# A graph network on one core: index copies, a mask and one mean change place

## Chip, cores and metric

One core of a Trainium2 chip runs the whole program in one launch. The metric is the device time of one execution in microseconds (us); the time given for a kernel is the median of its runs. Engines are named as in the profile: PE (TensorE, matrix products and transposes), DVE (VectorE), ACT (ScalarE), POOL (GpSimd, which here mostly issues indirect DMAs) and SP (SyncE, which issues the plain DMAs).

## What is computed

Four pre-norm layers of a graph network on x of 100000 nodes x 64 features with 50000 edges, sorted by destination. With `ln` the layer normalization:

```python
h = relu(ln(x)); x = x + spmm(spmm(h))                 # msgs = edge_weight * h[src], summed by dst, twice
h = relu(ln(x)); x = x + GCN(h, W, b)                  # degree-normed sum of (h @ W)[row] and self loops
h = relu(ln(x)); x = x + MLP2(h + segment_sum(h[src])) # GIN, two 64x64 layers
h = relu(ln(x)); m = MLP(cat(h[src], h[dst], edge_attr)); x = x + MLP(cat(h, segment_sum(m, dst)))
```

## The kernel before

Edges lie in 128 partitions of 392 columns. A unit is 14 columns of all partitions (128 x 14 x 64 values), so there are 28 units, two of them (b = 0, 1) in a step and 14 steps. Nodes are worked dense, 56 units of 128 x 14 nodes, two "lanes" at a time. An indirect DMA moves one row of 64 values for each partition, so a unit takes 14 gathers or 14 scatters, each issued by POOL with a column of 128 indices. The tile with the indices of the next gathers is `isl[b]`, that with the indices of the next scatters `osl[b]`. Each stage has its own program for each engine, in a fixed order written by hand, with semaphores between them (`after.wait_ge` on POOL, `own.wait` and `dve.wait_ge` on DVE); a few stages are written out for their first and last steps and loop (`Fori`) over the rest.

- Preparation. SP loads edges, weights and biases and clears the tables in memory; DVE works out keys, run counts and node numbers (`dstc_i` at L1826). DVE then centres the weights and biases of two layers (L1867 to L1882) in the tiles `cc`, raises `s_bias`, and with PE's answer finishes the keys and raises `s_prep`. POOL waits for `s_bias`, builds the mask `pick` (L915, L917), waits for `s_prep` and gathers the rows of the first two units.
- First hop (`hop0`). For each unit DVE compares the keys (PE spreads them, ACT counts them), normalizes the gathered rows and scales them with the edge weight; PE merges rows of equal destination; ACT copies the sums to `acc[b]`; DVE writes the place of each sum to `k0_i`. POOL copies that unit's part of `k0_i` to `osl[b]` and the next step's part of `dstc_i` to `isl[b]`, then issues 14 scatter-adds into `hop`, two at a time behind the landing of the two before, with the next step's 14 gathers between them. SP stores each unit's gathered rows to `xu` and copies x in 25 pieces. POOL waits for that store before it gathers over the rows.
- Second hop. Runs over `hop` and scatter-adds to `xu`; here DVE writes `osl` itself.
- Passes. A pass of DVE's, PE's and ACT's program (`one_pass`) works on two dense units of two layers and, with k = 0 or k = 1, on a source step: POOL gathers rows of the two halves b = 0, 1 of that step. With k = 0 DVE takes the mean of the gathered rows (`source_mean`, L2182), subtracts it (`source_centre`, L2189, which raises `centred` and so releases POOL's next gathers into that half), and goes on to a running sum. With k = 1 it adds gathered rows to loaded ones (`source_sum`, L2165, raises `ga_free`) and goes on with a product. There are 14 passes with k = 0, two without a source step, and 14 with k = 1, of which the last three have no dense work.
- Last stage. POOL gathers a step's rows (`t_gather`) and scatters another step's results to `out` (`t_scatter`); DVE's program is `last_pass`. POOL copies `ptr_i` to `isl[b]` and `out_idx` to `osl[b]` before them.

DVE's order in a pass, where the change touches it:

```python
if k == 0:
    source_mean(own, i, 1)      # top of the pass
...
dense_add(l, "x3", 0)
if k == 0:
    source_centre(own, i, 0, first)
dense_centre(own, j, 0)
```

Of the kernel before, what the change touches and what calls it, by code (L numbers as in the profile page):

```python
# [5 lines left out]
P = 128  # L6
N = 100000
E = 50000
D = 64
# [5 lines left out]
G = 14  # L15
# [30 lines left out]
class Signal:  # L46
# [20 lines left out]
    def check(self, key):  # L67

        order = [*self.early, *self.keys, *self.keys, *self.late] if self.early else self.keys
        assert order[self.raised % len(order)] == key, (key, order, self.raised)  # L70
        self.raised += 1

# [85 lines left out]
def gnn(nc, x, src, dst, edge_attr, edge_weight, W1g, b1g, W2a, b2a, W2b, b2b, mW1, mb1, mW2, mb2, uW1, ub1,  # L158
        uW2, ub2, out):
    ctx = ExitStack()  # L160
    with ctx:
# [77 lines left out]
        xin, hin, xw, h, vt, ga = (pair(n, unit) for n in ("xin", "hin", "xw", "h", "vt", "ga"))  # L239
# [22 lines left out]
        first_sq = pair("first_sq", unit)  # L262
# [27 lines left out]
        norm_s = {"l1": [full_tile[:, :, :] for full_tile in first_sq], "l2": [ccu[q][1] for q in range(2)],  # L290
# [7 lines left out]
        bias_f = cc[0][:, :, :].rearrange("p g d -> p (g d)")[:, 0:4 * 512].rearrange("p (k c) -> p k c", k=4)  # L298
        bias_part = cc[1][:, :, :].rearrange("p g d -> p (g d)")[:, 0:2 * 512].bitcast(BF16).rearrange("p (k c) -> p k c", k=4)
# [71 lines left out]
        s_prep = sem("dve_prep_done")  # L371

# [472 lines left out]
        def _(pool):  # L845
# [18 lines left out]
            for j in range(2):  # L864
# [5 lines left out]
                           allow_small_or_imprecise_dtypes=True).then_inc(s_rowno, 1)  # L870
            nodes_max = pool.to_reg(N - 1)
# [36 lines left out]
            def gather(o, table, idx, s, columns=range(G)):  # L908
                for g in columns:
# [4 lines left out]
            after.wait_ge(s_bias, 1)  # L914
            nc.gpsimd.memset(pick[:, :, :], 1.0).then_inc(s_pick, 1)  # L915
            after.wait_ge(s_pick, 1)
            nc.gpsimd.affine_select(out=pick[:, :, :], in_=pick[:, :, :], pattern=[[-1, G], [0, P]], base=0,  # L917
                                    channel_multiplier=1, compare_op=ALU.is_equal, fill=0.0).then_inc(s_pick, 1)
            after.wait_ge(s_prep, 1)
# [37 lines left out]
            base += 4 * STEPS - 2  # L957
# [37 lines left out]
            for k, f in enumerate(sp_):  # L995
# [7 lines left out]
                def body(i, first):  # L1003
                    for b in B2K:
# [7 lines left out]
                        after.wait_ge(s_slot, base + 2 * i + b + 1)  # L1012
# [16 lines left out]
            def t_gather(i, slots, first=False):  # L1029
# [7 lines left out]
            def t_scatter(i, slots, first=False):  # L1037
                for b in B2K:
# [4 lines left out]
                    slot_copy(osl[b][:, :], out_idx[:, bass.ds(tcol(i, b), G)])  # L1043
                    after.wait_ge(s_slot, base + slots + b + 1)
# [7 lines left out]
            t_gather(0, 0, True)  # L1052
            t_gather(1, 2)
            t_gather(2, 4)
            t_scatter(0, 6, True)
            t_gather(3, 8)
            with pool.Fori(2, STEPS - 2) as i:
                t_scatter(i - 1, 4 * i + 2)
                t_gather(i + 2, 4 * i + 4)
            for i in (STEPS - 3, STEPS - 2, STEPS - 1):  # L1060
                t_scatter(i, 2 * STEPS + 2 * i)
# [12 lines left out]
        def _(pe):  # L1074
# [257 lines left out]

            passes(pe, one_pass, 0, 0)
# [132 lines left out]
        def _(act):  # L1466
# [31 lines left out]
            def hop0(i, first):  # L1498
                f = hops[0]
                for b in B2K:  # L1500
                    for g in range(G):
# [8 lines left out]
                    ln_squares(f, i, [b], "l", xc)  # L1510
                    ln_stds(f, i, [b], "l")
# [224 lines left out]
        def _(dve):  # L1736
# [89 lines left out]
            link(V.tensor_copy(dstc_i[:, :], tmp[:, :]))  # L1826
            link(V.tensor_scalar(flag[:, :], dst_f[:, :], F, None, ALU.is_equal))
# [39 lines left out]
            dve.wait_ge(s_weights, WEIGHTS * 16)  # L1867
            for t, n in ((wg[:, :], 2), (w2b[:, :], 2), (bias_f[:, BG, 0:HB * C], HB), (bias_f[:, B2, 0:HB * C], HB)):
                by_node = t.rearrange("p (r c) -> p r c", c=C)
                mean, own_part = by_node[:, :, D:C], by_node[:, :, 0:D]  # L1870
                link(V.tensor_reduce(by_node[:, :, D], own_part, X, ALU.add))
                link(V.tensor_scalar(by_node[:, :, D], by_node[:, :, D], 1.0 / D, None, ALU.mult))
                link(V.scalar_tensor_tensor(own_part, mean.broadcast_to([P, n, D]), -1.0, own_part, ALU.mult, ALU.add))
            for p in range(3):
                link(V.tensor_copy(bias_part, bias_f))
                if p == 0:
                    link(V.tensor_scalar(bias[:, :, :], bias_part, ident[:, 0:1], None, ALU.mult))
                else:
                    link(V.scalar_tensor_tensor(bias[:, :, :], bias_part, ident[:, p:p + 1], bias[:, :, :], ALU.mult, ALU.add))
                if p < 2:  # L1880
                    link(V.tensor_tensor(bias_f, bias_f, bias_part, ALU.subtract))
            dve.sem_inc(s_bias, 1)  # L1882
# [79 lines left out]

            own = Own(dve, hops[0].dve)

            def hop0(i, first):
                f = hops[0]
                own.step(i)
                for b in B2K:
# [6 lines left out]
                    for j, columns in enumerate(HALF):  # L1975
                        dve.wait_ge(*f.picked.at(i, ("k", b, j)))
# [5 lines left out]
                    layer_norm(own, f, i, "l", [b], {b: full(ga[b])}, {b: full(us[b])},  # L1982
                               {b: [(f.got[b], 16 * G * (i + 1))]},
                               scale=lambda q: wt[:, bass.ds(ecol(i, q), G)],
                               final=lambda q, ins: f.rows.raise_by(ins, ("m", q)), centre={b: full(xc[b])})
# [27 lines left out]
                    own.wait(own.did(V.tensor_tensor(k0_i[:, at], k0, spare0[:, :], ALU.add)))  # L2013
# [3 lines left out]
            steps(dve, STEPS, hop0)  # L2017
# [220 lines left out]
            def one_pass(k, i, first, j, l, between=None):  # L2238
# [8 lines left out]
                if k == 0:  # L2247
                    source_mean(own, i, 1)
# [69 lines left out]

            def last_pass(i, first=False, more_steps=True):
# [8 lines left out]
                agg_at = {}  # L2328
# [39 lines left out]
                if more_steps:  # L2368
# [14 lines left out]
                    for b in B2K:  # L2383
                        own.wait(tt.rows.at(j, ("us", b)))
# [119 lines left out]
                else:  # L2504
                    for b in B2K:
                        dve.wait_ge(*tt.taken.at(i, ("u1", b)))
                        tt.o_ready.raise_now(dve, ("o", b))

            def first_step():
# [71 lines left out]
                for b in B2K:  # L2581
                    own.wait(tt.rows.at(0, ("us", b)))
# [66 lines left out]
```

## Time and profile before

| what | value |
|---|---|
| median of 3 runs | 5040.37 us (5039.02 to 5042.32) |
| the profiled execution | 5035.89 us, of which the span from first to last instruction is 5034.2 us |
| busy, of the span | PE 72%, POOL 67%, DVE 60%, PE's weight loads 58%, ACT 40% |
| PE's mean granted clock | 0.757 of full speed |
| indirect DMAs issued by POOL | 1568 gathers and 1176 scatters of the stages' units |
| moved by DMA | 424.52 MB in 323987 packets |

Busy shares are averages over stages with different limits. Times in the rows below are from the start of the span in us; a row of a timeline gives start, duration, engine, line, operation, what it writes and reads, and in brackets how long the engine had been idle and what ended that. A row of busy times gives the stretch, its length, the busy us of PE, PE's weight loads, DVE, ACT and POOL (instructions in brackets), PE's granted clock, the share of the DMA engines' time and GB/s. A line's own view gives its instructions (least, median and longest duration in ns, first and last start) and then the idle time before them with the number of waits. The trace names a tile by what lay there first: `cc` for `pick`, `src_i` for `k0_i`, `map_idx` for the index of k = 0.

### The profile page before, as it was taken

How to read it: one execution, taken by the hardware profiler on the slowest of the kernel's cores; microseconds unless marked ns; L12 is line 12 of the kernel's file. 1: busy time of each engine (PE TensorE's matmuls, PEld its weight loads, DVE VectorE, ACT ScalarE, POOL GpSimd, SP SyncE). 2: the span in 40 equal slices, each digit the busy share in tenths (PEclk: the TensorE clock that was granted, in tenths of full speed). 3: DMA queues.
4: the chain of work that ended last, by engine and by line, in shares of the span. 5: the costliest groups of instructions: out<-in, count | busy, mean ns of one | idle time of the engine just before them, and what ended most of it. 6: DMA issues, size and time to landing. Idle time of an engine off the chain costs nothing.

```text
span 5034.2 us, 70499 instructions
## 1 busy us (share of the span) xinstructions
PE 3610.3 (72%) x18706; PEld 2899.4 (58%) x18706; DVE 2999.8 (60%) x7177; ACT 2008.6 (40%) x5132; POOL 3381.9 (67%) x2949
## 2 busy tenths in 40 slices
PE   4766666666469999956566667878754987888884
PEld 2544344344269999944444545666643776667663
DVE  6444344344245555546677765888865776667671
ACT  3443443443301111124444444555532554545552
POOL 4777777777668888865545533656565677777764
PEclk8766766766655555568778878989886998989996
DMA  6233323322234444423222322444443323232320
GB/s 202 45 54 55 51 47 55 55 44 47 38 59 71 69 72 66 56 62 97 89 88 88 100 93 72 156 136 147 144 153 111 104 79 112 71 112 79 104 73 20
DMA packets 323987, 424.52 MB, mean 84 GB/s; under 512 B 207631, under 2 KB 225525, under 8 KB 323380
## 3 DMA queue, kind: packets, MB, share of 16 engines
q1 hardware_dynamic: 147908, 335.87, 19.1%
q0 software_dynamic: 176000, 87.72, 14.5%
q8 instruction: 35, 0.57, 0.0%
q14 instruction: 44, 0.36, 0.0%
HBM read 245.53 MB, written 212.59 MB: 91 GB/s over the span
## 4 chain that ended last, share of the span: by engine, by line
POOL 46%; issue 25%; DMA 10%; PE 7%; DVE 6%; ACT 1%; POOLq 1%; DVEq 0%; SPq 0%; ACTq 0%
POOL ga L910 25%; POOL out_x L1046 8%; POOL hop L947 7%; DMA hop<-acc,osl 6%; POOL xu L983 4%; PE mm L1086 2%; DMA xu<-acc,osl 2%; PE tp L1241 1%; PE tp L1228 1%; DVE xin L1938 1%; DMA ga<-table,isl 1%; DVE wide L2080 1%; POOL isl L906 1%; PE mm L1105 1%; PE mm L1079 1%
## 5 line engine op out<-in xcount | busy, mean ns | idle before, releaser
L910 POOL DMA_INDIRECT ga<-table,isl x784 | 809.3, 1032 | 271.3 <-issue 231.0
L947 POOL DMA_INDIRECT hop<-acc,osl x392 | 635.3, 1621 | 177.5 <-issue 130.1
L983 POOL DMA_INDIRECT xu<-acc,osl x392 | 620.2, 1582 | 141.4 <-issue 99.4
L1176 PE MATMUL tp<-us,wide 128*128 128x64 f32 x1568 | 341.0, 422 | 351.2 <-DVE us L1922 351.2
L1176 PEld LDWEIGHTS tp<-us,wide 128*128 128x128 f32 x1568 | 336.6, 332 | 357.7 <-issue 357.7
L1046 POOL DMA_INDIRECT out_x<-acc,osl x392 | 437.4, 1116 | 133.9 <-issue 114.7
L910 POOL DMA_INDIRECT ga<-xu,isl x392 | 404.4, 1032 | 139.0 <-issue 118.0
L1228 PE MATMUL tp<-us,wide 128*128 128x64 f32 x1568 | 416.8, 422 | 105.5 <-DVE wide L2080 104.7
L910 POOL DMA_INDIRECT ga<-in_x,isl x392 | 393.1, 1003 | 119.8 <-issue 98.1
L1191 PE MATMUL tp<-xw,cc 128*128 128x394 f32 x784 | 399.8, 605 | 95.0 <-ACT found L1509 94.7
L1079 PE MATMUL mm<-ident,wide 128*128 128x128 f32 x1176 | 211.4, 340 | 338.0 <-DVE wide L2138 228.6
L1228 PEld LDWEIGHTS tp<-us,wide 128*128 128x128 f32 x1568 | 380.1, 332 | 110.1 <-issue 81.7
L1241 PE MATMUL tp<-acc,wide 128*128 128x64 f32 x1560 | 423.4, 427 | 0.8
L1079 PEld LDWEIGHTS mm<-ident,wide 128*128 128x128 f32 x1176 | 173.8, 178 | 380.0 <-DVE wide L2138 252.0
L1537 ACT ACTIVATE acc<-tp,h 128x64 f32<-128x64 f32 x392 | 101.6, 310 | 709.8 <-PE tp L1241 576.2
L1901 DVE TENSOR_REDUCE st<-ga 128x14 f32<-128x896 f32 x28 | 30.4, 1085 | 594.6 <-DMA ga<-in_x,isl 594.6
L1241 PEld LDWEIGHTS tp<-acc,wide 128*128 128x128 f32 x1560 | 372.0, 329 | 20.6 <-ACT acc L1537 5.8
L1191 PEld LDWEIGHTS tp<-xw,cc 128*128 128x128 f32 x784 | 138.4, 215 | 341.6 <-ACT found L1509 319.6
L1938 DVE SCALAR_TENSOR_TENSOR acc<-acc,same,h 128x64 f32<-128x64 f32 x782 | 222.1, 284 | 94.0 <-DVE acc L1938 11.8
L1505 ACT ACTIVATE hin<-tp,xw 128x391 bf16<-128x391 f32 x392 | 232.9, 594 | 26.0 <-PE tp L1191 25.3
L1564 ACT COPY cc<-mm 128x896 f32<-128x896 f32 x168 | 151.2, 900 | 197.3 <-PE mm L1079 197.3
L1507 ACT ACTIVATE hin<-tp,hin 128x391 bf16<-128x391 f32 x392 | 229.6, 586 | 0.0
(368 smaller groups left out, 8738.8 us busy)
## 6 DMA issues: line engine op xcount, KB each, us to landing
wide<-xu SPq DMA_DIRECT2D x84, 448.0 KB, 4.0
zx<-key_rows SPq DMA_DIRECT2D x28, 896.0 KB, 4.6
out_x<-wide SPq DMA_DIRECT2D x56, 448.0 KB, 3.7
table<-acc SPq DMA_DIRECT2D x56, 448.0 KB, 2.6
xin<-xs SPq DMA_DIRECT2D x56, 448.0 KB
wide<-table SPq DMA_DIRECT2D x56, 448.0 KB
xu<-in_x SPq DMA_DIRECT2D x25, 1000.0 KB
hop<-zeros SPq DMA_DIRECT2D x1, 12544.0 KB, 35.7
```

Source lines behind the costliest of these rows:

```text
L910: nc.gpsimd.indirect_dma_start(o[:, g, :], None, table, bass.IndirectOffsetOnAxis(idx[:, g:g + 1], 0)).then_inc(s, 16)
L947: nc.gpsimd.indirect_dma_start(hop, bass.IndirectOffsetOnAxis(osl[b][:, g:g + 1], 0), acc[b][:, g, :], None, bounds_check=hop_max, oob_is_ ...
L983: nc.gpsimd.indirect_dma_start(xu, bass.IndirectOffsetOnAxis(osl[b][:, g:g + 1], 0), acc[b][:, g, :], None, bounds_check=all_max, oob_is_e ...
L1046: nc.gpsimd.indirect_dma_start(out, bass.IndirectOffsetOnAxis(osl[b][:, g:g + 1], 0), acc[b][:, g, :], None, bounds_check=nodes_max, oob_i ...
L1079: t = nc.tensor.transpose(o[0:w, j * P:j * P + P], blk, ident[:, :])
L1176: t = nc.tensor.matmul(o[:, g * D:g * D + D], equal[b][:, c, (g % 2) * P:(g % 2) * P + P], us[b][:, c, :], start=n == 0, stop=n == 1)
L1191: f.key_row.raise_by(nc.tensor.matmul(tp[1][:, at:at + KEYS], reach[:, g * P:g * P + P], key_steps, start=True, stop=True), ("g", b, g))
L1228: t = nc.tensor.matmul(o, equal_run[:, 2 * q + n, mine:mine + P], us[b][:, 2 * q + n, :], start=n == 0, stop=alone and n == 1)
L1241: t = nc.tensor.matmul(o, equal_run[:, c, 2 * P + mine:3 * P + mine], passed[:, c, :], start=False, stop=n == 1)
L1505: nc.scalar.activation(sign_out[:, 2 * (g % 2), 0:EC], tp[1][:, at + 3:at + KEYS], ACT.Sign, bias=key_high[:, column], scale=-1.0, accum_o ...
L1507: nc.scalar.activation(sign_out[:, 2 * (g % 2) + 1, 0:EC], tp[1][:, at + 3:at + KEYS], ACT.Sign, bias=key_low[:, column], scale=-1.0, accu ...
L1938: ins = V.scalar_tensor_tensor(o(g), prev, factor[:, bass.ds(col + g, 1)], msg(g), ALU.mult, ALU.add)
```

## The change

Work changes engine and place; what is computed stays the same.

- Preparation: `pick` is built at POOL's start. A new semaphore `s_node`, raised behind `dstc_i`, is what POOL's first gathers wait for. The centring of weights becomes a function that DVE calls after the first step of the first hop; its bias tiles move from `cc` to `xf` (the former `xin` and `first_sq` in one), and PE waits for `s_bias` before the passes. In the first unit the row statistics come before the key comparison on DVE and ACT.
- First hop: DVE writes the places straight to `osl[b]` and copies `dstc_i` to `isl[b]`. For that it waits that the scatters of two units before have landed. POOL's two copies and its wait for them go.
- Passes with k = 0: `source_mean` of half 1 moves from the top of the pass to behind `source_centre` of half 0.
- Passes with k = 1: POOL gathers half 1 first, then half 0.
- Last stage: DVE copies `ptr_i` to `isl[b]` and `out_idx` to `osl[b]`; POOL keeps only the first step's copies. DVE's last but one pass is written out of the loop.

```diff
@@ preparation, POOL and DVE
+            nc.gpsimd.memset(pick[:, :, :], 1.0).then_inc(s_pick, 1)
...
-            after.wait_ge(s_bias, 1)
-            nc.gpsimd.memset(pick[:, :, :], 1.0).then_inc(s_pick, 1)
...
-            after.wait_ge(s_prep, 1)
+            after.wait_ge(s_node, 1)
...
             link(V.tensor_copy(dstc_i[:, :], tmp[:, :]))
+            dve.sem_inc(s_node, 1)
...
-            dve.wait_ge(s_weights, WEIGHTS * 16)
-            for t, n in ((wg[:, :], 2), (w2b[:, :], 2), (bias_f[:, BG, 0:HB * C], HB), (bias_f[:, B2, 0:HB * C], HB)):
...
+            hop0(0, True)
+            centre_weights()
+            with dve.Fori(1, STEPS - 1) as i:
+                hop0(i, False)
+            hop0(STEPS - 1, False)
@@ first hop, POOL
                     after.wait_ge(s_index, 2 * i + b + 1)
-                    slot_copy(osl[b][:, :], k0_i[:, bass.ds(ecol(i, b), G)])
                     if more_steps:
-                        slot_copy(isl[b][:, :], dstc_i[:, bass.ds(ecol(i + 1, b), G)])
                         after.wait_ge(s_kept[b], 16 * (i + 1))
-                    after.wait_ge(s_slot, base + 4 * i + 2 * b + 2 if more_steps else base + 4 * i + b + 1)
@@ first hop, DVE
+                    if more_steps:
+                        next_in = own.did(V.tensor_copy(isl[b][:, :], dstc_i[:, bass.ds(ecol(i + 1, b), G)]))
...
-                    own.wait(own.did(V.tensor_tensor(k0_i[:, at], k0, spare0[:, :], ALU.add)))
+                    if not first:
+                        dve.wait_ge(f.added, 16 * G * (2 * i + b - 1))
+                        dve.sem_inc(s_passed, 1)
+                    own.wait(own.did(V.tensor_tensor(osl[b][:, :], k0, spare0[:, :], ALU.add)))
+                    if more_steps:
+                        own.wait(next_in)
@@ passes
-                    for b in B2K:
+                    for n, b in enumerate(B2K if k == 0 else B2K[::-1]):
...
-                if k == 0:
-                    source_mean(own, i, 1)
...
                     source_centre(own, i, 0, first)
+                    source_mean(own, i, 1)
@@ last stage, POOL
-                    slot_copy(isl[b][:, :], ptr_i[:, bass.ds(tcol(i, b), G)])
-                    after.wait_ge(s_slot, base + slots + b + 1)
+                    if first:
+                        slot_copy(isl[b][:, :], ptr_i[:, bass.ds(tcol(i, b), G)])
+                        after.wait_ge(s_slot, base + b + 1)
...
-                    slot_copy(osl[b][:, :], out_idx[:, bass.ds(tcol(i, b), G)])
-                    after.wait_ge(s_slot, base + slots + b + 1)
@@ last stage, DVE
+            def next_slots(n, b):
+                n = 0 if isinstance(n, int) and n == STEPS else n
+                return V.tensor_copy(isl[b][:, :], ptr_i[:, bass.ds(tcol(n, b), G)])
...
+                            out_slot[b] = own.did(V.tensor_copy(osl[b][:, :], out_idx[:, bass.ds(tcol(i, b), G)]))
...
-                        own.wait(tt.rows.at(j, ("us", b)))
+                        next_in = own.did(next_slots(j + 1, b))
+                        own.wait(tt.rows.at(j, ("us", b)), next_in)
                         tt.ga_free.raise_now(dve, ("g", b))
```

## Rows read from the trace of the kernel before

**Rows 1.** The page, chain of work that ended last, shares by engine.
```profile
POOL 46%; issue 25%; DMA 10%; PE 7%; DVE 6%; ACT 1%; POOLq 1%; DVEq 0%; SPq 0%; ACTq 0%
```

**Rows 2.** Busy times: length, engines (instructions), clock, DMA; first hop, k=0, last stage.
```profile
111.12:1418.00 1306.88, 800.58 (x2993) 543.29 (x2992) 535.29 (x1649) 521.01 (x1971) 1010.52 (x810) 0.68 0.30 48
...
2178.00:2996.00 818.00, 500.68 (x2689) 382.11 (x2689) 551.36 (x969) 359.59 (x759) 422.23 (x422) 0.80 0.29 91
...
3823.00:5034.20 1211.20, 963.98 (x6144) 778.81 (x6144) 788.90 (x1616) 589.45 (x1088) 854.99 (x843) 0.89 0.28 86
```

**Rows 3.** Timeline of POOL, preparation to the first scatter.
```profile
56.26 1.58 POOL L915 MEMSET cc<- 14x1792 f32 x1 [49.19 <-DVEq L1882]
...
60.57 1.16 POOL L910 DMA_INDIRECT ga<-in_x,isl  x1 [0.66 <-POOL isl L906]
...
91.15 1.86 POOL L910 DMA_INDIRECT ga<-in_x,isl  x1 [0.30 <-issue]
...
111.12 1.64 POOL L947 DMA_INDIRECT hop<-acc,osl  x1 [0.88 <-POOL isl L906]
```

**Rows 4.** Timeline of DVE, preparation and the first unit's rows.
```profile
24.27 0.36 DVE L1826 CAST dstc_i<-tmp 128x392 int32<-128x392 f32 x1
...
37.42 0.29 DVE L1871 TENSOR_REDUCE wg<-wg 128x2 f32<-128x128 f32 x1 [0.15 <-DVE mt L1864]
...
53.79 2.35 DVE L1879 SCALAR_TENSOR_TENSOR bias<-cc,ident,bias 128x2048 bf16<-128x2048 bf16 x1
...
91.10 1.09 DVE L1904 SCALAR_TENSOR_TENSOR xc<-st,ga 128x896 f32<-128x896 f32 x1
```

**Rows 5.** Timeline of POOL, the start of a unit in the first hop.
```profile
202.42 0.20 POOL L906 COPY osl<-src_i 128x14 int32 x1
...
203.78 1.63 POOL L947 DMA_INDIRECT hop<-acc,osl  x1 [1.02 <-issue]
```

**Rows 6.** k=0: L2189's and L2182's own view, timelines of POOL and DVE.
```profile
L2189 DVE SCALAR_TENSOR_TENSOR xc<-st,ga x25: 1081/1084/1124, 2296.4 to 2995.9; 128x896 f32<-128x896 f32 x25
...
  DMA ga<-xu,isl: 144.9, 14
...
2355.32 0.80 POOL L906 COPY isl<-map_idx 128x14 int32 x1 [17.40 <-DVE xc L2189]
...
2396.85 1.08 DVE L2182 TENSOR_REDUCE st<-ga 128x14 f32<-128x896 f32 x1 [9.59 <-DMA ga<-xu,isl]
```

**Rows 7.** k=1: L2165's own view, all passes, then the eleven of the loop.
```profile
  DMA ga<-table,isl: 62.9, 13
...
L2165 DVE TENSOR_TENSOR us<-hin,ga x22: 1081/1088/1094, 3180.9 to 3697.3; 128x896 f32<-128x896 f32 x22
...
  DMA ga<-table,isl: 39.4, 11
```

**Rows 8.** Last stage: timelines of POOL (one step) and DVE (two early steps).
```profile
4449.25 0.20 POOL L906 COPY osl<-out_idx 128x14 int32 x1
4450.34 1.03 POOL L1046 DMA_INDIRECT out_x<-acc,osl  x1 [0.88 <-POOL osl L906]
...
4530.59 0.20 POOL L906 COPY osl<-out_idx 128x14 int32 x1
...
4038.53 2.07 DVE L1901 TENSOR_REDUCE st<-wide 128x14 f32<-128x896 f32 x2
...
4112.54 2.07 DVE L1901 TENSOR_REDUCE st<-wide 128x14 f32<-128x896 f32 x2
```

**Rows 9.** SP's timeline in preparation, and the list of DMA issues.
```profile
31.19 27.89 SPq L633 DMA_DIRECT2D hop<-zeros  x1
...
attr_sorted<-in_edge_attr SPq DMA_DIRECT2D x1, 6250.0 KB, 23.8
```

**Rows 10.** Timelines of POOL: a unit boundary of the second hop; unit 26.
```profile
1719.74 1.56 POOL L983 DMA_INDIRECT xu<-acc,osl  x1 [0.30 <-ACT acc L1537]
...
1329.30 1.63 POOL L947 DMA_INDIRECT hop<-acc,osl  x1 [0.28 <-POOL osl L906]
```

More of the change, by code:

```diff
@@ L71, in check, with repeat @@
         self.raised += 1
+    def repeat(self):
+        self.raised -= len(self.keys)
     def raise_by(self, instruction, key):
@@ L238, in gnn @@
         unit = [P, G, D]
-        xin, hin, xw, h, vt, ga = (pair(n, unit) for n in ("xin", "hin", "xw", "h", "vt", "ga"))
+        hin, xw, h, vt, ga = (pair(n, unit) for n in ("hin", "xw", "h", "vt", "ga"))
+        xf = sb("xf", [P, 4, G, D])
+        xin, first_sq = [xf[:, b] for b in range(2)], [xf[:, 2 + b] for b in range(2)]
         zx = sb("zx", [P, 4, G, D])
@@ L289, in gnn @@
         lane_v, lane_z = [ccu[q][2] for q in range(2)], zz
-        norm_s = {"l1": [full_tile[:, :, :] for full_tile in first_sq], "l2": [ccu[q][1] for q in range(2)],
+        norm_s = {"l1": first_sq, "l2": [ccu[q][1] for q in range(2)],
                   "l3": [ccu[q][1] for q in range(2)]}
@@ L870, in _ @@
                            allow_small_or_imprecise_dtypes=True).then_inc(s_rowno, 1)
+            nc.gpsimd.memset(pick[:, :, :], 1.0).then_inc(s_pick, 1)
+            after.wait_ge(s_pick, 1)
+            nc.gpsimd.affine_select(out=pick[:, :, :], in_=pick[:, :, :], pattern=[[-1, G], [0, P]], base=0,
+                                    channel_multiplier=1, compare_op=ALU.is_equal, fill=0.0).then_inc(s_pick, 1)
             nodes_max = pool.to_reg(N - 1)
@@ L1011, in body @@
                         slot_copy(isl[b][:, :], index[:, bass.ds(ecol(i, b), G)])
-                        after.wait_ge(s_slot, base + 2 * i + b + 1)
+                        after.wait_ge(s_slot, base + 2 * i + n + 1)
                         gather(ga[b], table, isl[b], f.got[b])
@@ L1026, in _, with t_gather @@
                 after.wait_ge(s_fixed, 32 * (k + 1))
-            def t_gather(i, slots, first=False):
+            def t_gather(i, first=False):
                 for b in B2K:
@@ L1331, in one_pass @@
                 dense_first(j, 0)
+            pe.wait_ge(s_bias, 1)
             passes(pe, one_pass, 0, 0)
@@ L1500, in hop0 @@
                 for b in B2K:
+                    if first and b == 0:
+                        ln_squares(f, i, [b], "l", xc)
+                        ln_stds(f, i, [b], "l")
                     for g in range(G):
@@ L1509, in hop0 @@
                         f.counted.raise_by(nc.scalar.copy(found3[b][:, g, :], tp[1][:, at:at + 3]), ("g", b, g))
-                    ln_squares(f, i, [b], "l", xc)
-                    ln_stds(f, i, [b], "l")
+                    if not (first and b == 0):
+                        ln_squares(f, i, [b], "l", xc)
+                        ln_stds(f, i, [b], "l")
                     act.wait_ge(*f.merged.at(i, ("m", b)))
@@ L1967, in hop0 @@
                 own.step(i)
+                more_steps = not (isinstance(i, int) and i == STEPS - 1)
                 for b in B2K:
@@ L1975, in hop0 @@
                     for j, columns in enumerate(HALF):
+                        if first and b == 0 and j == 0:
+                            scaled_rows(f, i, b)
                         dve.wait_ge(*f.picked.at(i, ("k", b, j)))
@@ L1981, in hop0 @@
                     compare(own, f, i, b, True)
[L1982 to L1985, printed above, removed]
+                    if not (first and b == 0):
+                        scaled_rows(f, i, b)
+                    if more_steps:
+                        next_in = own.did(V.tensor_copy(isl[b][:, :], dstc_i[:, bass.ds(ecol(i + 1, b), G)]))
                     dve.wait_ge(*f.counted.at(i, ("g", b, G - 1)))
@@ L2506, in last_pass @@
                         dve.wait_ge(*tt.taken.at(i, ("u1", b)))
+                        own.wait(out_slot[b])
                         tt.o_ready.raise_now(dve, ("o", b))
@@ L2581, in first_step @@
                 for b in B2K:
-                    own.wait(tt.rows.at(0, ("us", b)))
+                    next_in = own.did(next_slots(1, b))
+                    own.wait(tt.rows.at(0, ("us", b)), next_in)
                     tt.ga_free.raise_now(dve, ("g", b))
@@ L2610, in _ @@
             last_pass(0, first=True)
-            with dve.Fori(1, STEPS - 1) as i:
+            with dve.Fori(1, STEPS - 2) as i:
                 last_pass(i)
+            for signal in (tt.rows, tt.taken, tt.variance, tt.centred, tt.gx_free, tt.in_free, tt.ga_free):
+                signal.repeat()
+            last_pass(STEPS - 2)
             last_pass(STEPS - 1, more_steps=False)
```

68 lines of the change are left out of this document (36 added, 32 removed).

## Prediction

> **What bounds the kernel now.** I read the page first. GpSimd (POOL) carries 46% of the chain that ended last and "issue" 25% [rows 1]; neither says in which stage, so I read the busy times by stretch next. POOL is busy 1010 of 1307 us in the first hop and 855 of 1211 us in the last stage. In the source passes of k=0 no engine is busy for even seven tenths (POOL 422, DVE 551, PE 501 of 818 us) [rows 2]. So the first hop and the last stage should be POOL issuing indirect DMAs back to back, and the passes a loop of waits.
>
> The timelines show this. In preparation POOL does its second piece of work at 56.26, after 49.19 us of waiting for the last of DVE's centring of weights, gathers from 60.57, and scatters first at 111.12 [rows 3]. DVE had the node numbers as integers at 24.27 + 0.36 = 24.63, and centring the weights takes it from 37.42 to 53.79 + 2.35 = 56.14, that is 18.7 us [rows 4]. In the first hop's loop one POOL instruction follows another at 0.30 us, but at a unit's end come two copies and a gap of 1.02 us: from the first copy at 202.42 to the scatter at 203.78 are 1.36 us [rows 5]. In the passes of k=0 DVE waits 144.9 us in 14 waits at L2182, the mean of the gathered rows, for POOL's gathers, while POOL waited 17.40 us for DVE's centring before it could start them [rows 6]. In those of k=1 it waits 62.9 us in 13 waits at L2165, the sum with the gathered rows, 39.4 us of it in the 11 passes of the loop [rows 7]. In the last stage a copy at 4449.25 is followed by a scatter at 4450.34, and the same copy comes again at 4530.59, so a step is 81.3 us [rows 8].
>
> **Preparation.** POOL's first gathers now wait for 24.63 instead of 56.14 plus its own 3.5 us of building a mask, which moves to where POOL had nothing to do. They start near 25.8, 34.8 us earlier. DVE's chain to the first keys loses 18.7 us, or some 17 if an answer of PE that the centring now covers is then waited for. These gains don't all reach the first scatter. POOL's scatters in a unit also wait until that unit's gathered rows are stored. Those stores are on SP's queue, behind a clear of `hop` whose issue alone takes SP until 31.19 + 27.89 = 59.08, and behind the 6.25 MB copy of edge attributes, which took 23.8 us to land [rows 9]. By DVE's chain alone (10 us of POOL's 34.8 meet rows that aren't asked for yet) the first scatter would stand at 84, 27 earlier; with that queue between 87 and 99. I take 93, a gain of 18. The centring moves behind the first two units. DVE is busy 535 of 1307 us in this stretch [rows 2], 19 of 46.7 us in a unit, so the 27 idle us of one unit cover its 18.7; without that cover it would cost up to 18.7 once. Beside it POOL now issues its bound scatters. One gather took 1.86 us instead of 0.95 while DVE ran a two-input operation of 1.09 us [rows 3, 4], an excess of 0.91; most gathers beside such operations show none. The centring has 11.1 us of two-input operations (four of 2.3 and four short ones) and 4.4 of casts and scalings; at 0.83 us of excess for each (0.91 of 1.09) that is 0 to 13. I take 4. Net gain 14, bounds 4 and 25.
>
> **First hop.** POOL loses 54 copies (28 and 26) at 28 unit starts. DVE writes the slot into its place by an operation that it had anyway and adds 26 copies of 0.17 us, the length of its 128x14 operations, in its idle time. If the boundary then goes at the usual 0.30 instead of 1.36, it gains 1.06. The second hop, whose index DVE already writes, goes over its unit boundary at 0.30 [rows 10], inside the same kind of loop; and behind the one copy of the last but one unit, which stands outside the loop, the scatter at 1329.30 waited 0.28 [rows 10], so it is the copies addressed by a loop register that are dear. Twenty-seven boundaries at up to 1.06 are 29 us. Part may come back, because SP starts the store of a unit's rows at each boundary and POOL's next scatters wait for landings: the lower bound, 8, lets 0.8 us a boundary be waited for there, the upper is 30. I take 22, three quarters, since in the hop without copies no such wait shows [rows 10]. DVE gets a wait, that the scatters of two units before have landed. Behind it on DVE stand the next unit's comparisons, and for them PE, ACT and POOL. POOL is by then one unit further, so they landed some 45 us before the slot is needed; the chain from a unit's rows to its first scatter was about 21 us in the first unit (the second statement on the rows stands at 91.10, the scatter at 111.12 [rows 3, 4]). Cost nothing; if the landings came a whole unit late, that slack would be gone.
>
> **Passes, k=0.** 25 centrings (two in a pass) from 2296.4 to 2995.9 make a pass 58.3 us. Today DVE asks for the mean of the gathered rows of half 1 at the top of the pass; they land 2396.85 - 2355.32 = 41.5 us after POOL's copy, 43 after the centring that released it [rows 6]. The rest of that pass was done by 2396.85 - 9.59 = 2387.26. Moved behind the centring of half 0, the same operation is asked for when its rows are long there. What is late next is ACT's square of the dense rows; I put that wait at 1.1 us, as DVE takes 1.08 for as many elements [rows 6]. So each wait gives itself less 1.1: 144.9 - 14 x 1.1 = 129.5. The mean itself (1.08 us) stays in the pass. A pass falls from 58.3 to about 49, above the 43 that POOL's round takes, so POOL isn't the bound; DVE's 551/14 = 39.4 us a pass [rows 2] leave room too. I take 129, between 95 (a quarter comes back as other waits) and 155: PE stands still in the wait too, its granted clock here is 0.80 of full speed against 0.89 in the last stage [rows 2], and of the two levels (1.2 and 2.4 GHz) it would have the higher one for more of its 501 us.
>
> **Passes, k=1.** DVE frees half 1 first, but POOL gathers half 0 first and so waits for the second sum. In the new order it starts one sum (some 6 us) earlier, and the half that DVE wants first lands one half's gathers, 20 us, earlier. Of the 11 waits in the loop (39.4 us) again 1.1 each remain: 27, taken as 26. The pass, by 22 sums from 3180.9 to 3697.3 [rows 7] 51 us, becomes 48.6. The last ones (23.5) stand where no dense work is left and POOL's 43 us round is the period; that round can lose the 6 us of starting late, less what its sums and copies then add, but not its 28 gathers at 1.25 us: 3 to 4 us in each of three passes, 10. Sum 36; bounds 10 and 55.
>
> **Last stage.** POOL is never idle in the loop, so its instructions are the step. Four copies a step each stretch a gap of 0.30 to 1.09, the copy at 4449.25 to the scatter at 4450.34 [rows 8]: 4 x 0.79 less a little = 3.06, in 10 steps 31, and 1 outside. The new period is 78.2. DVE's own chain took 4112.54 - 4038.53 = 74.0 us a step [rows 8] before POOL had become the bound, so it doesn't take over. DVE's four copies cost it 0.7 us. Taking DVE's last pass out of the loop adds no work. Take 32, bounds 10 and 35.
>
> **Sum.** 14 + 22 + 129 + 36 + 32 = 233. The profiled execution took 5035.89 (span 5034.2): 4803. The median of the runs is 4.5 above that execution, so I predict 4807.
>
> **A rule against the change.** The row on contention above [rows 3, 4] shows one gather lengthened by 0.91. The Trainium skill (SBUF — State Buffer, "Who interferes with whom") states that a VectorE copy in a two-port mode takes a port pair shared with GpSimd for its whole length, so that GpSimd's descriptor writing stops. By that page the change would move work onto the engine that stalls POOL. The trace agrees in single gathers, but not in most. By that rule the time is the third rival's, 4827; by most rows it is 4807.
>
> **Rivals.** First, the passes give back half: the dense pipeline of PE and ACT has its own chain, and removing one wait moves it to others. For it: k=1 has only 3.6 us of waits in a pass and yet takes 51 us. Against: in k=0 DVE stands still 10 us in each pass, and it had all the rest of the pass behind it by then. 165 becomes 82, time 4890. Chance 0.14.
>
> Second, taking the copies out doesn't close the gaps, because they are those of loop and branch. For it: the gap is marked "issue". Against: the second hop's boundary [rows 10]. 54 us fewer gained, 4861. Chance 0.06.
>
> Third, DVE's copies hold POOL up each time: 26 + 55 copies of 0.17 us by 0.83 are 11 us, and 9 more beside the centring (13 less the 4 taken): 4827. Single gathers speak for it, the many undisturbed ones against it. Chance 0.10.
>
> Fourth, slower: the mean in the middle of the pass waits for gathers that land later than a pass. The pass is then POOL's round; it decides when that round goes from 43 over 58.3, and overcomes the other 104 us at 58.3 + 104/14 = 65.7, beyond which the time is above 5040. At 67 us it would be 5058. Nothing in the rows lengthens 28 gathers so far. Chance 0.02.
>
> **Numbers.** My forecast has 0.68, and alone it would lie between 4765 and 4845. With the rivals the range is 4750 to 4890: the low end takes k=0, k=1 and the first hop near their upper bounds, the high end is the first rival. Within 0.2% (10 us, about what a measurement of this kernel can tell from no change) or slower need k=0 to fail and more: faster 0.95, same 0.02, slower 0.03.
>
> **What would show it.** The first scatter near 93; 0.30 at unit boundaries of the first hop; no DVE idle at L2182 and 49 us from one centring of half 0 to the next; at L2165 little waiting and a pass of 48.5; a last-stage step of 78.2. Wrong would be: waits of the same length at other lines of the passes, boundaries still above 1 us, or POOL's scatters lengthened wherever DVE copies.

## The result and the profile after

The changed kernel takes 4779.36 us (median of 8 runs, 4774.78 to 4783.85) against 5041.35 us of the kernel before on the same chip; the ratio is 0.9477 with a 95% interval of 0.9466 to 0.9488, 5.2% faster. Its profiled execution took 4770.64 us, with a span of 4768.8. I had predicted 4807 in a range of 4750 to 4890.

The time of the two profiled executions, cut at the same events (times of first and last starts from each line's own view and from the timelines; "alone" is the experiment of that part by itself, below):

| stretch | forecast | between the profiles | that part alone |
|---|---|---|---|
| start to the first scatter | -18 | 111.12 to 92.97: -18.2 | |
| first hop, to the first scatter of the second | +4 - 22 | 1323.9 to 1325.9: +2.0 | 0.9993 [0.9983, 1.0002], some -4 |
| second hop | 0 | 742.7 to 743.2: +0.5 | |
| to the last centring of half 0, k=0 | -129 | 818.1 to 664.4: -153.7 | 0.9695 [0.9679, 0.9711], -154 |
| to the last sum, k=1 | -36 | 789.4 to 738.7: -50.7 | 0.9894 [0.9877, 0.9911], -53 |
| to the end of the last scatter | -32 | 1230.8 to 1185.6: -45.2 | 0.9912 [0.9891, 0.9933], -44 |
| rest | 0 | 18.1 to 18.1 | |

So the sum came out 32 us too small (233 for 265 between the profiles), and one of its terms, the gain of the first hop, is missing altogether. Here and below the gain of an experiment in us is its ratio applied to the time before; it differs from the difference of the two medians by up to 4 us.

The chain of work that ended last, by engine, for [rows 1]:

```profile
PE 7%; POOL 7%; issue 4%; DVE 3%; ACT 2%; DMA 1%; DVEq 0%; SPq 0%; POOLq 0%; ACTq 0%
```

These shares add up to a quarter of the span, so the chain reaches back only over the end of the program and can't be set against the one of before; the stretches have to be read one by one.

The first rows are POOL's timeline of preparation in the changed kernel, which answers to [rows 3].

```profile
25.86 1.15 POOL L920 DMA_INDIRECT ga<-in_x,isl  x1 [0.51 <-POOL isl L916]
...
92.97 1.63 POOL L949 DMA_INDIRECT hop<-acc,osl  x1 [29.88 <-DMA xu<-ga]
```

The gathers start at 25.86, and the first scatter is at 92.97. What ended its wait of 29.88 us is the store of gathered rows, `xu<-ga`, on SP's queue, as forecast; ACT had finished the sums at 90.02.

Now the start of a unit in the first hop, in POOL's timeline, to set against [rows 5]: first a unit at whose start SP issues a store and a piece of x, then one at whose start it issues the store alone (the 25 pieces have run out).

```profile
520.99 1.62 POOL L949 DMA_INDIRECT hop<-acc,osl  x1 [0.30 <-issue]
522.91 1.58 POOL L949 DMA_INDIRECT hop<-acc,osl  x1 [0.30 <-issue]
524.79 1.03 POOL L920 DMA_INDIRECT ga<-in_x,isl  x1 [0.30 <-issue]
526.13 0.98 POOL L920 DMA_INDIRECT ga<-in_x,isl  x1 [0.31 <-issue]
529.21 1.62 POOL L949 DMA_INDIRECT hop<-acc,osl  x1 [2.10 <-DMA hop<-acc,osl]
...
1223.49 1.62 POOL L949 DMA_INDIRECT hop<-acc,osl  x1 [0.30 <-issue]
...
1228.64 0.98 POOL L920 DMA_INDIRECT ga<-in_x,isl  x1 [0.31 <-issue]
1229.92 1.62 POOL L949 DMA_INDIRECT hop<-acc,osl  x1 [0.30 <-issue]
```

SP's timeline in the same two stretches:

```profile
522.15 0.34 SPq L671 DMA_DIRECT2D xu<-ga  x1
522.54 0.52 SPq L674 DMA_DIRECT2D xu<-in_x  x1
...
1224.67 0.34 SPq L671 DMA_DIRECT2D xu<-ga  x1
```

The boundary is closed in both units: 0.30 before the first scatter. But where SP also issues its 1000 KB piece of x, the third scatter waits 2.10 us for the first two to land; beside the store alone nothing is waited for. A stretch here is the time from one pair of scatters to the next. The first of a unit's seven stretches takes 8.0 to 8.8 us in most units with a piece, 6.43 and 6.41 in the two that have gathers and no piece; the six others take 6.42 to 6.43 nearly everywhere between the first unit and the last two.

The busy times (columns as in [rows 2]) for the source passes of k=0, from the end of the second hop to the last centring of half 0 as in the table:

```profile
2162.00:2826.45 664.45, 477.88 (x2689) 372.26 (x2689) 548.40 (x967) 361.07 (x759) 438.67 (x422) 0.88 0.35 112
```

It is 154 us shorter than in [rows 2] with the same work of DVE in it (548 for 551 us), and PE's granted clock in it is 0.88 where it was 0.80. The two lines' own views, which answer to [rows 6] and [rows 7], are next; idle time before the line in us, number of waits.

```profile
L2208 DVE TENSOR_REDUCE st<-ga x28: 1076/1079/1085, 2197.2 to 2827.5; 128x14 f32<-128x896 f32 x28
...
  DMA ga<-xu,isl: 3.6, 1
...
L2191 DVE TENSOR_TENSOR us<-hin,ga x28: 1081/1085/1093, 2960.3 to 3565.1; 128x896 f32<-128x896 f32 x28
...
  DMA ga<-table,isl: 12.8, 2
```

Of 144.9 us of waiting at the mean 3.6 are left, of 62.9 at the sum 12.8, none of it in the loop: it lies in the first pass of k=0 and in the last two of k=1. A pass takes 47.8 us on average with k=0 (622 us from the first centring of half 0 to the fourteenth) and 47.8 with k=1.

In the last stage POOL goes from gathers to scatters without a gap; its timeline, for [rows 8]:

```profile
4205.94 0.95 POOL L920 DMA_INDIRECT ga<-table,isl  x1 [0.30 <-issue]
4207.19 1.02 POOL L1046 DMA_INDIRECT out_x<-acc,osl  x1 [0.30 <-issue]
...
4285.17 1.02 POOL L1046 DMA_INDIRECT out_x<-acc,osl  x1 [0.30 <-issue]
```

This step is 77.98 us; the first eleven intervals between steps average 77.5.

### The profile page after: what moved, and what is told of

It reads as the page before. It is cut to its first block and busy times, and to the rows that moved or that the text cites. A ratio compares the mean times of both kernels' runs of the same rounds, so it can differ in the third digit from the quotient of the medians.

```text
span 4768.8 us, 70129 instructions
## 1 busy us (share of the span) xinstructions
PE 3565.2 (75%) x18706; PEld 2875.9 (60%) x18706; DVE 3007.9 (63%) x7259; ACT 2011.5 (42%) x5132; POOL 3383.4 (71%) x2841
## 5 line engine op out<-in xcount | busy, mean ns | idle before, releaser
L920 POOL DMA_INDIRECT ga<-table,isl x784 | 828.9, 1057 | 266.6 <-issue 232.2
L920 POOL DMA_INDIRECT ga<-xu,isl x392 | 430.4, 1098 | 137.1 <-issue 113.2
L1079 PE MATMUL mm<-ident,wide 128*128 128x128 f32 x1176 | 201.1, 329 | 158.5 <-DVE wide L2182 91.8
L1086 PE MATMUL mm<-cc,u1s 128*128 128x512 f32 x448 | 215.4, 607 | 69.4 <-ACT zx L1577 47.5
L1482 ACT COPY vt<-tp 128x896 f32<-128x896 f32 x196 | 169.1, 906 | 144.6 <-PE tp L1079 143.5
```

What stands on the lines that cost most here:

```text
L920: nc.gpsimd.indirect_dma_start(o[:, g, :], None, table, bass.IndirectOffsetOnAxis(idx[:, g:g + 1], 0)).then_inc(s, 16)
L1079: t = nc.tensor.transpose(o[0:w, j * P:j * P + P], blk, ident[:, :])
L1086: t = nc.tensor.matmul(o[:, c:c + n], weights, flat(src_)[:, c:c + n], start=True, stop=extra is None)
```

## The experiments

### Where the first hop's gain went

Four kernels, two by two: the first hop's part of the change, and the pieces of x. The pieces are cut in 6 parts each (167 KB), and SP issues a part behind each pair of scatters of the unit:

```diff
                 if u < PIECES:
-                    at = slice(u * N // PIECES, (u + 1) * N // PIECES)
-                    sp.dma_start(x1[at, :], x[at, :]).then_inc(s_x1_init, 16)
+                    for q in range(1, HB):
+                        n = (HB - 1) * u + q
+                        at = slice((n - 1) * N // (PIECES * (HB - 1)), n * N // (PIECES * (HB - 1)))
+                        if u:
+                            sp.wait_ge(hops[0].added, 32 * ((u - 1) * HB + q))
+                        sp.dma_start(x1[at, :], x[at, :]).then_inc(s_x1_init, 16)
...
-            after.wait_ge(s_x1_init, (PIECES + 1) * 16)
+            after.wait_ge(s_x1_init, (PIECES * (HB - 1) + 1) * 16)
```

**hop_copies_only**: on the kernel before, the hunks "first hop, POOL" and "first hop, DVE" of the change alone.

```diff
-                    slot_copy(osl[b][:, :], k0_i[:, bass.ds(ecol(i, b), G)])
...
-                        slot_copy(isl[b][:, :], dstc_i[:, bass.ds(ecol(i + 1, b), G)])
...
+                        next_in = own.did(V.tensor_copy(isl[b][:, :], dstc_i[:, bass.ds(ecol(i + 1, b), G)]))
...
-                    own.wait(own.did(V.tensor_tensor(k0_i[:, at], k0, spare0[:, :], ALU.add)))
...
+                        dve.wait_ge(f.added, 16 * G * (2 * i + b - 1))
...
+                    own.wait(own.did(V.tensor_tensor(osl[b][:, :], k0, spare0[:, :], ALU.add)))
```

> The kernel before with only the first hop's part of the change: VectorE puts both index columns into place. Theory (the pieces of x that SP copies at the start of each unit delay the landing of the unit's first scatters, and take back what the closed boundary gives): boundary 0.30 us, first stretch between two scatter pairs of a unit 8.2 instead of 7.3 us, unit period 46.7 as before; time within 5 us of the kernel before. As I predicted it: 22 us less. Rival (VectorE's added copies lengthen GpSimd's scatters): no gain either, but with scatters longer than 22.8 us in a unit's sum.

Measured: 5036.13 against 5042.97 us, ratio 0.9993 [0.9983, 1.0002]. Of POOL's timeline, the third scatter of a unit:

```profile
535.80 0.98 POOL L910 DMA_INDIRECT ga<-in_x,isl  x1 [0.30 <-issue]
539.09 1.62 POOL L944 DMA_INDIRECT hop<-acc,osl  x1 [2.31 <-DMA hop<-acc,osl]
```

The 14 scatters of a unit are busy 22.41 us, less than before (22.7 to 22.9), so DVE's copies don't lengthen them, and the rival is out. The wait for landing takes back the boundary: from the third unit on 46.7 to 47.1 us a unit with a piece (one takes 47.4), 45.0 in the two without.

**before_spread**: the kernel before with the pieces spread.

> The kernel before with the 25 pieces of x cut in 6 parts each, which SP issues one by one behind each pair of scatters of the unit instead of at its start. Theory: the first stretch goes from 7.3 to 6.6 us as in the units that have no piece, the copies' gap of 1.36 stays, 24 x 0.7 = 17 us less. Rival (the pieces do not matter): no change; or each part delays the pair beside it and the unit gets longer.

Measured: 5028.81 us, ratio 0.9971 [0.9961, 0.9980], 15 us less. The first stretch takes 6.6 to 6.9 us, the stretch over the boundary 7.5 as before.

**hop_copies_spread**: both edits.

> Both: the first hop's part of the change and the pieces of x spread over the unit. Theory: each stretch 6.43 us, unit period 45.0, 24 x 1.8 = 43 us less than before, which is more than the sum of the two alone (0 and 17). Rival (the pieces do not matter): the same as the first hop's part alone.

Measured: 4992.77 us, ratio 0.9908 [0.9892, 0.9925], 46 us less, where the two alone give 4 and 15. From the second unit to the 26th a unit takes 44.9 to 45.0 us.

**x1_spread**: the changed kernel with the pieces spread.

> The changed kernel with the pieces of x spread over the unit. Theory: unit period 45.0 in the first hop instead of 46.8, 24 x 1.8 = 43 us less than the changed kernel, about 4736. Rival (the pieces do not matter): 4779.

Measured: 4732.55 us, ratio to before 0.9388 [0.9372, 0.9403], 45 us less than the changed kernel by the two ratios, 47 by the medians. Its timeline of POOL at the start of the unit at 506.48:

```profile
506.48 1.62 POOL L953 DMA_INDIRECT hop<-acc,osl  x1 [0.31 <-issue]
508.40 1.58 POOL L953 DMA_INDIRECT hop<-acc,osl  x1 [0.30 <-issue]
510.28 1.03 POOL L924 DMA_INDIRECT ga<-in_x,isl  x1 [0.30 <-issue]
511.62 0.97 POOL L924 DMA_INDIRECT ga<-in_x,isl  x1 [0.30 <-issue]
512.89 1.62 POOL L953 DMA_INDIRECT hop<-acc,osl  x1 [0.30 <-issue]
```

The same bytes cost nothing when they come in small parts spread over the unit (whether the size of a part or the moment of its issue does it was not separated). That settles the cause: POOL's order leaves a pair of scatters 6.42 us until the next pair, a landing beside 1448 KB of SP's transfers (piece and store) takes longer, and what the copies' gap had given it to land it now waits for.

### The passes and the last stage, each alone

**mean_only**, on the kernel before:

```diff
-                if k == 0:
-                    source_mean(own, i, 1)
...
                     source_centre(own, i, 0, first)
+                    source_mean(own, i, 1)
```

> The kernel before with only the mean of half 1 moved behind the centring of half 0 (k=0). Theory (the whole wait of 9.6 to 10.4 us in each pass goes, and no other wait grows in its place): a pass of 47.9 instead of 58.3 us, 150 us less than before, PE's granted clock in the stretch up from 0.80 to 0.88. As I predicted it: 129 less, a pass of 49. Rival (the gain in these passes comes partly from the other parts of the change): 100 to 120 less.

Measured: 4892.40 against 5047.32 us, ratio 0.9695 [0.9679, 0.9711], 154 us. The line's view (2.4 us of waiting left) and, in the second fence, the busy times of 463.6 us of its loop; in the third what DVE waited for in ten passes of the loop, in the kernel before and then here (us in all, times, longest):

```profile
L2182 DVE TENSOR_REDUCE st<-ga x28: 1074/1078/1086, 2222.5 to 2854.1; 128x14 f32<-128x896 f32 x28
...
  DMA ga<-xu,isl: 2.4, 1
```

```profile
2296.40:2760.00 463.60, 339.34 (x1915) 264.27 (x1914) 390.08 (x699) 254.04 (x534) 303.18 (x291) 0.89 0.37 115
```

```profile
DVE st L2182 <- DMA ga<-xu,isl: 97.1, 10, 10.4
DVE st L2127 <- ACT st L1556: 20.9, 20, 1.7
DVE st L2121 <- ACT cc L1548: 5.7, 10, 0.6
...
DVE mean_row L2151 <- PE mm L1119: 4.0, 3, 1.4
...
DVE mean_row L2151 <- PE mm L1119: 13.2, 10, 2.0
DVE st L2121 <- ACT cc L1548: 10.2, 10, 1.0
...
DVE st L2127 <- ACT st L1556: 3.7, 10, 0.4
```

A pass takes 47.9 us, 47.8 in the changed kernel, and the granted clock is 0.89. The one moved line gives the whole of it, and the rival is out. That no other wait grows did not hold: those for PE's product and for ACT's square grew by 9.2 and 4.5 us in ten passes, while those for ACT's deviations fell by 17.2.

**order_only**, on the kernel before:

```diff
-                    for b in B2K:
+                    for n, b in enumerate(B2K if k == 0 else B2K[::-1]):
...
-                        after.wait_ge(s_slot, base + 2 * i + b + 1)
+                        after.wait_ge(s_slot, base + 2 * i + n + 1)
```

> The kernel before with only GpSimd's order of gathers turned in the passes with k=1. Theory: a pass of 47.8 instead of 51.0 us and the passes without dense work shorter by some 9 us each, 50 to 60 us less than before. As I predicted it: 36 less, a pass of 48.6. Rival (the change's other parts bring the passes forward): under 30 less.

Measured: 4994.45 us, ratio 0.9894 [0.9877, 0.9911], 53 us. A pass takes 47.7 us, and DVE's waits at the sum fall to 13.8 us in 2, both at the end. Between the last three second sums, where some 9 us each were expected, it is 7.2 and 3.3 us less.

**last_only**, on the kernel before, the hunks of the last stage:

```diff
-                    slot_copy(osl[b][:, :], out_idx[:, bass.ds(tcol(i, b), G)])
-                    after.wait_ge(s_slot, base + slots + b + 1)
...
+                            out_slot[b] = own.did(V.tensor_copy(osl[b][:, :], out_idx[:, bass.ds(tcol(i, b), G)]))
...
+                        next_in = own.did(next_slots(j + 1, b))
```

> The kernel before with only the last stage's copies on VectorE and its last but one pass written out. Theory (the four copies and, once in two steps, a gap of 1.55 us that GpSimd shows in the loop go): a step of 77.5 instead of 81.3 us, 40 us less than before. As I predicted it: 78.2 and 32 less. Rival (VectorE's copies stall GpSimd): rows of scatters longer than 1.12 us in the mean and a step above 78.2.

Measured: 5004.97 us, ratio 0.9912 [0.9891, 0.9933], 44 us. A step of the loop takes 76.3 to 76.9 us; the scatters' mean is 1107 ns, where it was 1116. A mean of 392 would hardly show 0.14 us a copy, the rival's price; but of the 36 indirect DMAs that one of DVE's 56 index copies overlaps, 34 take 0.94 to 0.98 us as usual, and the two of 1.70 lie beside a two-input operation as well. So the copies on DVE don't lengthen them.

The four parts alone give 154 + 53 + 44 + 4 = 255 us; with 11 for the start (18.2 less 6.7 in the first unit, next), which was not run alone, this is 266 for the 262 to 265 of the whole. The intervals of the parts are 5 to 11 us to either side, so no help or hindrance between them is seen, and a small one is not excluded.

### The start

In the changed kernel the first unit takes 52.87 us instead of 46.14. Of POOL's timeline and, in the second fence, DVE's:

```profile
125.28 2.79 POOL L920 DMA_INDIRECT ga<-in_x,isl  x1 [0.31 <-issue]
128.37 2.50 POOL L920 DMA_INDIRECT ga<-in_x,isl  x1 [0.30 <-issue]
131.18 3.46 POOL L949 DMA_INDIRECT hop<-acc,osl  x1 [0.30 <-issue]
```

```profile
124.81 2.35 DVE L1966 SCALAR_TENSOR_TENSOR bias<-xf,ident,bias 128x2048 bf16<-128x2048 bf16 x1
127.20 2.29 DVE L1968 TENSOR_TENSOR xf<-xf 128x2048 f32<-128x2048 f32 x1
...
130.79 2.35 DVE L1966 SCALAR_TENSOR_TENSOR bias<-xf,ident,bias 128x2048 bf16<-128x2048 bf16 x1
```

POOL's gathers of 0.95 to 1.03 and scatters of 1.6 us take 1.5 to 1.8 us longer beside these two-input operations of the centring of weights. So I moved the centring between the first two units.

**centre_early**, on the changed kernel:

```diff
                     dve.sem_inc(s_index, 1)
+                    if first and b == 0:
+                        centre_weights()
...
             hop0(0, True)
-            centre_weights()
```

> The changed kernel with the centring of weights on VectorE between the first and the second unit (from about 79 us) instead of behind the second, so that most of it is done before GpSimd's first scatter. Theory (its two-input operations and casts lengthen GpSimd's DMAs beside them: 6.7 us in the first unit): the first unit takes 46 to 48 instead of 52.9 us, 5 us less than the changed kernel, about 4774. Rival (the first unit is long for SP's stores and the edge attributes in the queues): still 52 us, 4779, or later by the second unit's rows.

Measured: 4775.33 us, ratio to before 0.9462 [0.9446, 0.9477]. The first unit takes 47.5 us, but the third takes 49.3 (46.3 in the changed kernel): its third scatter waits 4.71 us for a landing, with a piece of x and a store beside it. So the theory holds for the first unit, where 5.4 us go; by the time alone this is not told from the changed kernel.

**spread_centre**: `x1_spread` and `centre_early` together.

> The changed kernel with the pieces of x spread over the unit and the centring of weights between the first two units. Theory (both add up: 47 and 4 to 6 us): about 4728, the first unit at most 47.5 us and the others 45.0. Rival (the shorter second and third units only showed what the pieces of x took, so that moving the centring gives nothing by itself): 4732, as with the spread alone.

Measured: 4728.77 us (4728.11 to 4729.52), ratio to before 0.9373 [0.9359, 0.9387]; the first unit takes 48.1 us, the third 46.1, nearly all others 44.9 to 45.0. 4 us below `x1_spread`, which ran on another chip; the ranges of the two (4731.35 to 4733.95 there) don't overlap, the intervals of their ratios do, so that the 4 us are seen only in the traces (the first three units take 139.2 us for 143.2). It is the fastest version here.

**spread_centre_attr**: the same, no piece of x before the first scatters, and the copy of the edge attributes issued in the second hop:

```diff
-            with sp.If(unsorted < 1):
-                sp.dma_start(long_rows(attr_s), long_rows(edge_attr)).then_inc(s_attr, 16)
...
-                if u < PIECES:
...
+                if 1 <= u <= PIECES:
...
             hop_loads(0)
+            with sp.If(unsorted < 1):
+                sp.dma_start(long_rows(attr_s), long_rows(edge_attr)).then_inc(s_attr, 16)
```

> The same, and SP issues the copy of the edge attributes only in the second hop and no piece of x before the first scatters, so that the first stores of gathered rows have only the clear of the hop table before them. Theory (the first scatter waits for that store): first scatter near 90 instead of 93, where ScalarE's sums bound it, 3 us less than with the centring alone, and no more than 5 us lost where the copy now lies: about 4725. Rival (the copy of 6.25 MB, 24 us, holds up the loads of the second hop): 4735 to 4750.

Measured: 4749.30 us, ratio to before 0.9414 [0.9399, 0.9428], 20 us slower than without that edit. POOL's timeline, first scatter and, in the second hop, the scatter behind the copy:

```profile
91.06 2.18 POOL L951 DMA_INDIRECT hop<-acc,osl  x1 [27.92 <-ACT acc L1523]
...
1418.10 1.56 POOL L986 DMA_INDIRECT xu<-acc,osl  x1 [18.48 <-DMA xu<-acc,osl]
```

The first half of the theory holds: the first scatter comes at 91.06 for 93.79 and now waits for ScalarE's sums, so the store had set it. The second half (no more than 5 us lost where the copy now lies) failed: a scatter behind the copy waits 18.48 us. The time is the rival's, but not by its path, which was a load held up; the wait is for the landing of a scatter.

## Why the prediction was right, and where it was not

**Preparation.** Right: the first scatter at 92.97 for 93, held by the store behind SP's queue, which `spread_centre_attr` shows by taking it away. That it came within 0.1 of 93 is luck, as 93 was picked between 87 and 99. With the centring beside it the first unit is 6.7 us longer, where I took 4 from a range of 0 to 13; `centre_early` gives 5.4 of it back. The Trainium skill (SBUF — State Buffer, "Who interferes with whom") states that a VectorE instruction with two inputs in SBUF contends with GpSimd instructions that read SBUF. The rows under "The start" agree for operations of 2.3 us, by 1.5 to 1.8 us each; not every DMA beside such an operation is lengthened (last section).

**First hop.** This is the step that failed: "Part may come back ... I take 22, three quarters, since in the hop without copies no such wait shows". All or nearly all of it came back; the time in the profiles is +2.0, of which 6.7 is the first unit with the centring, and alone the part gives 4 of the 29 us (-1 to 9 by its interval). That landings would be waited for was named, but not what delays them: the forecast named the store, and in the unit at 1223.49 the store alone costs nothing. The piece of x beside it does. The price was set by the second hop, where SP issues transfers of 448 and 896 KB 12 to 15 us apart and POOL, between its first scatter and its last, waited for a landing once, 1.19 us. The kernel before showed it. This is its third scatter of a unit, first with a piece (SP issued the store at 579.60 and the piece at 579.98), then with the store alone (1237.64):

```profile
587.13 1.62 POOL L947 DMA_INDIRECT hop<-acc,osl  x1 [1.24 <-DMA hop<-acc,osl]
...
1244.24 1.62 POOL L947 DMA_INDIRECT hop<-acc,osl  x1 [0.30 <-issue]
```

Its first stretches are 7.1 to 7.6 us with a piece (6.8 and 6.9 in the first two units), 6.75 and 6.62 without. What a scatter waits for there is its predecessors' landing; removing a gap ahead of it moves the issue but not the landing. With the pieces spread in both kernels the same part gives 31 us (46 less 15), so the 29 for the gap itself were right; what failed was to let three quarters of them through. The lower bound of 8 was still too high for the 4 measured, though the interval reaches it.

**Passes, k=0.** Right in kind; the size is 154 for 129. The whole wait for the rows went, 141 of 144.9 us. Two things were mis-sized beside it. ACT's square, to which I let 14 x 1.1 us, is waited for at 1.0 us a pass, but 0.6 of that was there before (10.2 and 5.7 us in ten passes), so this term was more than twice too large. And I left the other waits out of the sum: in ten passes those for ACT's deviations fell from 20.9 to 3.7 us and those for PE's product rose from 4.0 to 13.2 (`mean_only`; 14.6 in the changed kernel), 8 us less in all. These make some 146 of the 154; where the rest comes from is not told. PE's granted clock rose from 0.80 to 0.88, and it is busy 478 for 501 us; what the clock alone gives was not separated. The upper bound of 155 had it in it.

**Passes, k=1.** Right in kind, 51 (53 alone) for 36. A pass of the loop gives 3.2 us instead of 2.4, for the same term of 1.1; the passes without dense work gave 12 for 10; and 5.6 us came in the first pass, which I had not counted.

**Last stage.** Right in kind, 45 (44 alone) for 32. A step is 77.5 us for 78.2. The four copies explain 3.1 of the 3.7 us that a step of the loop lost on average; the rest is a gap of 1.55 us that POOL showed five times in the ten steps before, some 122 or 243 us apart, marked "issue". `mean_only` and `order_only`, which keep the copies, show it six and five times; the changed kernel and `last_only` don't. What it was is not settled; it stood ahead of gathers and scatters, not behind a copy or a wait. The ten steps give 37 of the 45 us, and the other 8 lie ahead of the loop and behind it, for which I had counted 1.

**Rivals.** The first (the passes give back half) is out: `mean_only` alone gives 154. The second (gaps stay) is out: they are 0.30. The third (copies on DVE stall POOL) is out for copies of 0.17 us: the indirect DMAs beside them take their usual time (`last_only`), and the stretch of the first hop in which a copy falls takes 6.42 us like the others (`x1_spread`). The row that I read for it [rows 3, 4] was a two-input operation and not a copy. The fourth (gathers land later than a pass) did not occur: 3.6 us of waiting in all.

That the total lay in the range is in part luck, as misses of opposite sign met in it: the passes and the last stage gave 53 us more than their terms, the first hop with its centring 20 less.

## What to carry to other kernels

An operation that waits for data at the top of a loop's body, when it is needed only in the middle, is worth moving before anything else; here its whole wait went, and the waits for the engines beside it fell a little too. A gap closed ahead of a DMA whose successor waits for its landing is worth nothing until that landing has been looked at: find a unit of the same loop in which the suspected neighbour is missing, and read the first stretch there. Large background transfers can be cut in parts and spread: 25 pieces of 1000 KB cost some 45 us in the changed kernel, the same bytes in 150 parts nothing that shows.

## What the runs showed of the hardware

- Parts of 167 KB behind each pair of scatters cost nothing (6.42 us a stretch), and neither does a store of 448 KB alone; 1000 KB at once beside that store make the next scatter wait about 1.8 us more for a landing, and behind a copy of 6250 KB one waited 18.48.
- In the kernel before, the wait behind a single copy on POOL that is addressed by a loop register is 0.81 to 0.93 us (one 1.35), for 0.2 us of work; behind a single copy with a fixed address it is 0.27 or 0.28, where nothing else is waited for, but for the first of all (0.66). Behind two copies in a row it is 1.02 to 1.06 in the loop and still 0.88 and 0.82 in the two units ahead of it.
- Two-input VectorE operations of 2.3 us lengthen a GpSimd indirect DMA beside them by 1.5 to 1.8 us, while index copies of 0.17 us show no effect (34 of the 36 indirect DMAs beside one in `last_only` take 0.94 to 0.98 us).
- Not every DMA beside such an operation is lengthened: of the gathers with k=0 before, 52 of the 132 that overlap a two-input operation of more than 1 us by over 0.3 us take more than 1.1 us, and of the 260 others none. In the changed kernel it is 101 of 172 and none of 220, and the mean of all 392 rises from 1032 to 1098 ns. Between the gathers of two passes POOL still waits 5 to 8 us for DVE there, so POOL's longer gathers don't set the pass.
